# Second layer of a fused two-layer transformer kernel: cross-attention rows normed a half step earlier and transposed ahead of the weighted sum

**Profile.** One profiled execution on the slowest core, in us unless ns is written; L12 is line 12 of the kernel. 1 busy time (PEld: TensorE's weight loads), 2 busy tenths in 40 slices (PEclk: granted clock), 3 DMA queues, 4 the chain that ended last, 5 costly groups with the idle time before them and its releaser, 6 DMA issues. The chain is left out here.

```text
span 828.4 us, 28385 instructions
## 1 busy us (share of the span) xinstructions
PE 770.4 (93%) x11300; PEld 669.5 (81%) x11300; DVE 552.7 (67%) x1173; ACT 480.6 (58%) x955; POOL 366.9 (44%) x503
## 2 busy tenths in 40 slices
PE   4899999999999999999999468999999998799997
PEld 3588888888888888888888457888888887689997
DVE  2677777777777777677654446777777766665552
ACT  2255655556555565555653337787878777675452
POOL 3123342333433334333324335788887778512111
PEclk9999999999999999999998578999999999899999
DMA  7411101111011110110001000000000000000001
GB/s 197 92 35 34 35 4 35 35 34 34 3 34 35 34 34 9 29 35 9 10 10 59 15 14 16 4 18 17 18 4 16 19 4 5 3 2 27 27 13 39
DMA packets 31749, 22.73 MB, mean 27 GB/s; under 512 B 13777, under 2 KB 30801, under 8 KB 31633
## 3 DMA queue, kind: packets, MB, share of 16 engines
q1 hardware_dynamic: 28992, 20.51, 8.9%
q10 hardware_dynamic: 2640, 0.53, 0.3%
HBM read 18.67 MB, written 2.10 MB: 25 GB/s over the span
## 5 line engine op out<-in xcount | busy, mean ns | idle before, releaser
L418 DVE TENSOR_REDUCE nmax<-banks 128x4 f32<-128x1024 f32 x128 | 156.4, 1222 | 64.5 <-PE banks L538 64.4
L331 ACT ACTIVATE pt<-banks 128x1024 f32<-128x1024 f32 x128 | 131.1, 1025 | 112.8 <-PE banks L579 112.8
L595 PE MATMUL banks<-vw,pt 128*64 128x65 f32 x4096 | 147.6, 225 | 0.0
L595 PEld LDWEIGHTS banks<-vw,pt 128*64 128x64 f32 x4096 | 129.8, 138 | 17.1 <-ACT pt L331 0.2
L573 PE MATMUL banks<-qh,ch 64*128 64x256 f32 x512 | 91.9, 331 | 0.5 <-ACT pt L331 0.2
L573 PEld LDWEIGHTS banks<-qh,ch 64*128 64x128 f32 x512 | 54.0, 185 | 34.0 <-issue 30.8
L579 PE MATMUL banks<-nm,first_row 64*128 64x256 f32 x512 | 78.8, 279 | 0.0
L577 PE MATMUL banks<-ql,ch 64*128 64x256 f32 x512 | 78.7, 279 | 0.0
L575 PE MATMUL banks<-qh,cl 64*128 64x256 f32 x512 | 78.6, 279 | 0.0
L231 POOL TENSOR_TENSOR rstd<-veps,neghalf 128x2 f32<-128x2 f32 x16 | 11.3, 705 | 151.2 <-DVE veps L402 151.2
L317 ACT ACTIVATE qh<-banks,qbias 128x512 fp32r<-128x512 f32 x64 | 44.1, 689 | 58.4 <-PE banks L526 58.4
(11 more groups left out here) (281 smaller groups left out, 2167.8 us busy)
## 6 DMA issues: line engine op xcount, KB each, us to landing
xd<-in_x SPq DMA_DIRECT2D x32, 128.0 KB, 2.8
cd<-in_ctx SPq DMA_DIRECT2D x32, 128.0 KB, 2.8
w_raw<-in_L_xattn_w SPq DMA_DIRECT2D x2, 1024.0 KB, 5.4
xp<-in_x SPq DMA_DIRECT2D x16, 128.0 KB, 2.1
ctx_tokens<-in_ctx SPq DMA_DIRECT2D x16, 128.0 KB, 2.2
out<-self_pT SPq DMA_DIRECT2D x8, 256.0 KB, 2.1
nm<-nmaxt SPq DMA_DIRECT2D x64, 4.0 KB
w_qkv_raw<-in_L_xattn_w_qkv SPq DMA_DIRECT2D x1, 768.0 KB, 5.0
```

Source lines behind the costliest of these rows:

```text
L331: nc.scalar.activation(pt[:, slot:slot + 2].rearrange("p e t q -> p e (t q)"), T, ACT.Exp).then_inc(s_exp, 1)
L418: nc.vector.tensor_reduce(out=nmax[:, n, :, j], in_=M.rearrange("p e (t k) -> p e t k", t=QT), op=ALU.max, axis=AX.X, negate=True).then_in ...
L595: last = mm(Y[d % 2][half * 64:half * 64 + 64, at:at + C0 + 1], pt[:, d % 2 * 2 + e, kt, queries:queries + 64], vw[:, p.par, n, kt, 2 * j ...
```

**Timings so far.**

- median of 3 runs: 829.63 us (827.91 to 831.42)
- profiled execution, own time: 830.29 us
- its span in the trace: 828.4 us
- mean granted TensorE clock: 0.973
- TensorE matmuls busy: 770.4 us, 93%
- VectorE busy: 552.7 us, 67%
- ScalarE busy: 480.6 us, 58%
- GpSimd busy: 366.9 us, 44%

**Reference program.**

```python
ln_out = layernorm(hidden_states, ln1_s, ln1_b)
qkv = ln_out @ w_qkv + b_qkv
q, k, v = jnp.split(qkv, 3, axis=-1)
ctx = merge_heads(attention(split_heads(q), split_heads(k), split_heads(v), ltor_mask))
x = hidden_states + ctx @ w_ao + b_ao
ln_out = layernorm(x, ln2_s, ln2_b)
q = ln_out @ w_q + b_q
kv = encoder_states @ w_kv + b_kv
k, v = jnp.split(kv, 2, axis=-1)
ctx = merge_heads(attention(split_heads(q), split_heads(k), split_heads(v), cross_mask))
x = x + ctx @ w_co + b_co
ln_out = layernorm(x, ln3_s, ln3_b)
return x + gelu(ln_out @ w1 + b1) @ w2 + b2
```

**Change tried.** The VectorE statistics and the GpSimd steps of the norm for cross attention go from self half i+1 to the cross half i in which the self result is added. ScalarE's scaling (`centre`) stays in the self half but goes ahead of the query copy. TensorE transposes these rows ahead of the values and the weighted sum instead of after them, and the wait for bank `T` goes with it. The high copy goes ahead of the value copies, and the low subtraction ahead of the normalising of the self result. For the last pair, what stood behind the loop on GpSimd stands in its last cross half.

```diff
--- before.py
+++ after.py
@@ -975,7 +975,7 @@
     def norm_pairs(i, o):
 
         if o.cross:
-            return [i - 2] if pair(i - 2) is not None else []
+            return []
         if i < 2:
             return [2 * i + 2, 2 * i + 3]
         return [i + 4] if pair(i + 4) is not None else []
@@ -1111,14 +1111,15 @@
                 mask_term(f2)
             if pair(b1) is not None:
                 residual(a, b1)
+            if a.cross and i == NP:
+                mlp_rstd(0)
+            if a.cross and pair(b2) is not None:
+                norm(CROSS, b2)
 
         for i in range(FIRST, LAST + 1):
             for stage in halves(i):
                 half(i, *stage)
             after(i)
-        mlp_rstd(0)
-        norm(CROSS, Z)
-
         add_mask(CROSS, B, 0)
         add_mask(CROSS, B, 1)
         shift(CROSS, B)
@@ -1217,6 +1218,8 @@
                 y_high(o, b2)
             if pair(b1) is not None:
                 exp(a, b1, 2)
+            if not a.cross and pair(f1) is not None:
+                centre(CROSS, f1)
             if a.cross and pair(f2) is not None:
                 cross_queries(f2, count(i))
             if not a.cross:
@@ -1232,10 +1235,10 @@
                 centre(o, p)
             if a.cross and i == NP:
                 mlp_high(0)
+            if o.cross and pair(f1) is not None:
+                cross_high(f1)
             if pair(f2) is not None:
                 v_copy(a, f2)
-            if o.cross and pair(f1) is not None:
-                cross_high(f1)
             if a.cross and self_double(i) is not None:
                 self_high(self_double(i))
             if a.cross and ctx_double(i) is not None:
@@ -1444,8 +1447,8 @@
                 norm(o, p)
             if pair(b2) is not None:
                 add_out(o, b2)
-            if a.cross and i == NP:
-                norm(CROSS, Z)
+            if a.cross and pair(b2) is not None:
+                norm(CROSS, b2)
             if not a.cross and i > 1 and self_double(i - 1) is not None:
                 self_low(self_double(i - 1))
             if not a.cross and ctx_double(i - 1) is not None:
@@ -1471,10 +1474,10 @@
                 mlp_low(0)
             if pair(sm) is not None:
                 maximum(o, sm, 1)
+            if o.cross and pair(f1) is not None:
+                cross_low(f1)
             if pair(b1) is not None:
                 normalise(a, b1)
-            if o.cross and pair(f1) is not None:
-                cross_low(f1)
             if a.cross and i < 1 and self_double(i) is not None:
                 self_low(self_double(i))
             if pair(f2) is not None:
@@ -1769,6 +1772,9 @@
                 mlp_transposes(0)
             if pair(b1) is not None:
                 transpose_p(a, b1, 1)
+            transpose_bank_free(i, a)
+            if o.cross and pair(f1) is not None:
+                transpose_cross(f1)
             if pair(f2) is not None:
 
                 if pair(b2) is not None:
@@ -1782,9 +1788,6 @@
                     pe.wait_ge(s_bof, 2)
                 wait(pe, o.done["yl"], count(b2 + 1))
                 weigh(a, b1)
-            transpose_bank_free(i, a)
-            if o.cross and pair(f1) is not None:
-                transpose_cross(f1)
             if a.cross and self_double(i) is not None:
                 d = self_double(i)
                 pe.wait_ge(o.done["xc"], 2 * d + 2)
```

**Estimate beforehand.** The prediction took TensorE, nearly always busy in the second layer, to set the pace where the change acts. Its terms, -8.8 + 7.5 + 2 = +0.7 us, gave 830.3 us, no change, range 823.5 to 836.

**Effect.** New time over old: 1.0042, so close to no change.

The changed kernel takes 832.54 us (median, 832.35 to 834.42) against 829.58 us: ratio 1.0042, 95% interval 1.0033 to 1.0051. That is 3.0 us or 0.36% by the medians, slower, but within half a per cent; the forecast was 830.3 us. One launch of a kernel further down ran at a mean granted TensorE clock of 0.568 and took 1184 us, and its ratio to the kernel before is taken without that launch.

A forecast was written before the change was run, and what follows sets the result against it.

The forecast's parts named there:

- TensorE's wait for the query product: End of each self half step: the wait for the transposed rows' low part, 0.55 us in 16 steps, vanishes, -8.8 us.
- the bank gives it back: Self half: TensorE waits until VectorE, after adding the output, frees the transposes' bank; 13 x 0.58 = about 7.5 us lost.
- the norm on VectorE would push TensorE by 0.1 to 0.2 us per step: Cross half: three norm instructions behind the add, 1.05 us against 0.29 and 0.61 us idle; 13 x 0.15 = 2 us lost.

**Why the prediction was right, and which of its terms were not.**

The prediction was 830.3 us, no change beyond half a per cent, range 823.5 to 836. Measured were 832.54 us against 829.58, 0.36% more. A step of the second layer has a self half, for self attention, and a cross half, for cross attention; 13 full steps in a row are compared here. They take 185.45 us before the change and 188.72 us after it. The forecast of no change held, but its size is in part luck, as the terms show.

**The main cause of the measured 3.0 us**, of which the 13 steps show 3.3, is a side effect of moving a wait. TensorE's wait for the PSUM bank of the transposes went ahead of the value product in both half steps, though only the self half transposes early. In the cross half its three conditions have long been met, but they were chained behind the one live wait (the one that still has to be met), that for the add of the self result. The value product then starts 0.36 us after the add instead of 0.05, and the cross half takes 7.70 us instead of 7.40. With these waits alone moved ahead in the kernel before, the cross half takes 7.69 us. With them alone put back in the changed kernel, the cross half falls to 7.50 us and the kernel takes 829.35 us, ratio 0.9995 (0.9971 to 1.0018) to the kernel before. Its 13 steps are only 1.05 us shorter than those of the changed kernel, though; in its trace 3.4 us more are gained behind them, at a granted clock of 1.00 against 0.96, and no run ties that to the waits. The 0.10 us that stay in each cross half are the norm, below. So the waits and the norm overlap: over the first ten steps the waits alone cost 2.8 us, the norm alone 1.5 us, and both together 3.0 us. The prediction did not have the term of the waits.

**That TensorE's wait for the query product**, at the end of each self half, **would vanish** was right in 14 of 16 places: 8.8 us in 16 waits became 2.0 us in 2, and those two stood there before. Its worth was put too low, 0.55 us per step. With the bank emptied in time, the self half falls from 6.97 to 6.10 us, 0.87 us: the two early transposes also fill the time in which TensorE waits for the add of the output, and cost nothing there (0.68 us from the transposes of the exponentials to the value product, with them as without).

**That the bank gives it back** was right, and worked out before the run from three rows: add, subtraction, value product. VectorE empties the bank only behind the add of the output, so TensorE stands 0.7 to 0.9 us ahead of the early transposes. The size was put at 0.58 us in 13 steps, 7.5 us, and is 0.87 us in 11: the prediction let the value product start when the bank came free, while the transposes start 0.26 us after that, behind two wait instructions, and the value product another 0.16 us later. Two late self halves without that wait take 6.14 and 6.02 us. Both terms missed by the same 0.3 us per step, and so they cancelled; that was luck. With VectorE's subtraction moved ahead of the add, into 1.25 us of idle time, the kernel takes 823.08 us, 0.8% faster than before the change. The Trainium skill, Perfetto Trace Analysis, Optimization Strategy, says that a gap which repeats on the busiest engine can mean too few buffers; here the gap repeats in every such step, and the order in which one engine empties the one buffer was enough to close it.

**That the norm on VectorE would push TensorE by 0.1 to 0.2 us per step** was right in size for ten of the steps, by another way than the one given. The prediction set 1.05 us of work against 0.29 and 0.61 us of idle time behind it. In fact the norm delays the keys, which stand ahead of those gaps: moved by itself it makes the cross half 7.50 us, because the keys are then written 0.25 us before the scores start instead of 1.36 us. In the last three steps it costs 0.6 to 0.7 us each, since TensorE there waits for VectorE's normalised cross result; by itself the norm makes the 13 steps 3.6 us longer, not 2. In the first ten steps of the changed kernel its 0.1 us is hidden under the 0.3 us by which TensorE is already late. So the sum's +2 us met a real +3.3 us whose larger part, in the first ten steps, has another cause.

Taken together per step: -0.87 us (early order), +0.87 us (bank), +0.30 us (satisfied waits, the norm beneath them). Over the first ten steps that is the 3.0 us measured there. The last three add 0.3 us: their self halves gain 1.7 us and their cross halves lose 1.9 us, which the norm alone makes as well. What lies behind the steps varies by more than a microsecond with TensorE's granted clock, so its share in the 3.0 us of the medians is not pinned down: the same work took 27.70 us at a mean of 0.82 after the change and 26.39 us at 0.87 before.

**What to carry to other kernels.**

Work moved to an earlier place brings the wait for its buffer along: look up who empties the buffer, and behind what that reader itself waits. Here VectorE could empty it before the add, and this alone turned 0.36% slower into 0.8% faster. And move a wait only where it is needed: a satisfied wait showed no cost where the engine had work queued, and did cost 0.3 us per cross half here, where it ended up behind a live wait on the critical engine.

**What the runs showed of the hardware.**

Satisfied waits on TensorE are not free in a chain behind a live one. Each wait instruction took 0.051 us, the next started 0.11 us after it, and the matmul behind three of them started 0.3 us later than one whose weight load carries the live wait itself. One satisfied wait alone added 0.03 us to the cross half. Behind the weighted sum, where TensorE has matmuls in hand, the same three conditions leave no idle time in front of the transposes that follow, and the cross half takes 7.40 us.

The Trainium skill, Perfetto Trace Analysis, Identifying Dependency Chains, says that an instruction waiting on several engines may get wait instructions put ahead of it with the further conditions. The traces agree: three of them stand ahead of the value product after the change, with five of its six conditions. Their time shows in the profile as idle time put down to the add, since that signal came last.
